# Attention graph network on one core: last layer's row scaling and stores, one-hot operands of 128 columns, early rows read one by one

### What does this kernel compute?

```python
def _layernorm(x, axis=-1, eps=1e-05):
    m = jnp.mean(x, axis=axis, keepdims=True)
    v = jnp.var(x, axis=axis, keepdims=True)
    return (x - m) / jnp.sqrt(v + eps)

# first layer
Z = jnp.matmul(X, W)
msg = Z[edge_src] * edge_vals[:, None]
agg = jax.ops.segment_sum(msg, edge_dst, num_segments=X.shape[0])
return jax.nn.relu(agg)

# second layer, four blocks
y = _cond_layer_norm(x, cond, s1_w[i], s1_b[i], b1_w[i], b1_b[i])
y = _sparse_attention(y, src, dst, wq[i], bq[i], wk[i], bk[i], wv[i], bv[i], wo[i], bo[i])
x = x + y
y = _cond_layer_norm(x, cond, s2_w[i], s2_b[i], b2_w[i], b2_b[i])
y = jax.nn.relu(y @ m_w1[i] + m_b1[i]) @ m_w2[i] + m_b2[i]
x = x + y

# fourth layer
for h in range(Ws.shape[0]):
    Wx = x @ Ws[h] + Wb[h]
    s = Wx[v_tgt] @ a_w[h, :d] + Wx[v_src] @ a_w[h, d:] + a_b[h]
    s = jax.nn.leaky_relu(s, negative_slope=0.2)
    alpha = _segment_softmax(s, v_tgt, n)
    outs.append(jax.ops.segment_sum(alpha[:, None] * Wx[v_src], v_tgt, num_segments=n))
return jnp.stack(outs, axis=1).reshape(n, -1)

x = _layernorm(x + _L0_gnn_ref(x, ...))
...
x = _layernorm(x + _L3_gnn_ref(x, ...))
```

### What was edited?

In the first layer the one-hot source rows are 1256 columns long, each product takes 128 of them as weights at the old stride of 125, and the output region covers 128 partitions. In the second layer the output bias has a buffer of its own, loaded at the last head's step 4; the four early rows are read one tile at a time at steps 1, 2, 6 and 7, and GpSimd adds the bias to them between its weight splits; the exponential's table step writes a spare value and is not waited for. In the fourth layer the statistics of the first 448 columns are taken during the last head and behind it, the last copy is split over ScalarE and VectorE, the second half is turned back into another bank, the standard deviations are computed by halves, even row tiles are scaled on VectorE and odd ones on ScalarE, and each pair of row tiles is stored as rows 0 to 111 and 112 to 124 (ROW_PARTS).

```diff
@@ -18,6 +18,7 @@
 TILES = NODES // TILE
+REACH = -(-(NODES - TILE + 128) // 8) * 8
 ETILES = EDGES // TILE
@@ -77,7 +78,7 @@
         ids = place("node_ids", [128, WIDE], F16)
-        onehot = place("onehot_source", [128, SETS, NODES], BF16)
+        onehot = place("onehot_source", [128, SETS, REACH], BF16)
         station = place("onehot_band", [128, 2, SETS, SPAN, BAND], BF16)
@@ -151,7 +152,7 @@
         def region(b):
-            return psum[0:TILE, (b % 2) * 3 * BANK:(b % 2) * 3 * BANK + TILES * SPAN * BAND]
+            return psum[:, (b % 2) * 3 * BANK:(b % 2) * 3 * BANK + TILES * SPAN * BAND]
@@ -315,7 +316,7 @@
                 dve.wait_ge(band_copied, b + 1)
-                view = region(b).rearrange("p (j k d) -> p j k d", k=SPAN, d=BAND)[:, :, 1:SPAN, :]
+                view = region(b)[0:TILE].rearrange("p (j k d) -> p j k d", k=SPAN, d=BAND)[:, :, 1:SPAN, :]
                 v.tensor_reduce(weight_src[0:TILE, :, b * BAND:(b + 1) * BAND], view.rearrange("p j k d -> p j d k"),
@@ -381,7 +382,7 @@
                                             ALU.is_equal).then_inc(band_half, 1)
-                        v.tensor_scalar(onehot[0:TILE, k, :], ids[0:TILE, 0:NODES], cols[0:TILE, 0, bass.ds(t + k, 1)], None,
+                        v.tensor_scalar(onehot[0:TILE, k, :], ids[0:TILE, 0:REACH], cols[0:TILE, 0, bass.ds(t + k, 1)], None,
                                         ALU.is_equal).then_inc(oh_ready, 1)
@@ -445,7 +446,7 @@
                     at = (b % 2) * 3 * BANK + k * BANK
-                    pe.matmul(psum[0:TILE, at:at + 2], zero[:, 0:TILE], zero[:, 0:2], start=True, stop=True, skip_group_check=True)
+                    pe.matmul(psum[:, at:at + 2], zero[:, :], zero[:, 0:2], start=True, stop=True, skip_group_check=True)
@@ -453,7 +454,7 @@
                     for k in range(TILES):
-                        mm = pe.matmul(region(b)[:, k * 128:(k + 1) * 128], onehot[0:TILE, q, k * TILE:(k + 1) * TILE],
+                        mm = pe.matmul(region(b)[:, k * 128:(k + 1) * 128], onehot[0:TILE, q, k * TILE:k * TILE + 128],
                                        station[0:TILE, bass.ds(at, 1), q, :, :].rearrange("p a k j -> p (a k j)"),
@@ -603,7 +604,7 @@
                 act.wait_ge(oh_free, SETS * end + SETS)
-                view = region(b).rearrange("p (j k d) -> p j k d", k=SPAN, d=BAND)
+                view = region(b)[0:TILE].rearrange("p (j k d) -> p j k d", k=SPAN, d=BAND)
                 nc.scalar.activation(count_src[0:TILE, :, b * BAND:(b + 1) * BAND], view[:, :, 0, :], ACT.Copy).then_inc(band_copied, 1)
@@ -664,6 +665,7 @@
         self.tiny = place("log_floor", [128, 1], F32)
+        self.spare = place("exponential_of_one", [128, 1], F32)
         self.stats = place("norm_stats", [128, 2, 6], F32)
@@ -749,6 +751,7 @@
         v_l = place("values_low", [128, TILES, DIM], BF16)
+        out_bias = packer(nc, VALUES_AT + TILES * DIM * 2)("output_bias_row", [128, HEADS1, 2 * HDIM1], F32)
         hidden = packer(nc, VALUES_AT)("hidden_rows", [128, 2, CHUNKS, 250], F32)
@@ -779,7 +782,7 @@
         x_spilled = sem("x_spilled")
-        x_early = sem("x_early")
+        x_early = [sem(f"x_early_{k}") for k in range(EARLY // 2)]
         x_back = [sem(f"x_back_{k}") for k in range((TILES - EARLY) // 2)]
@@ -803,7 +806,6 @@
         exped = sem("exped")
-        exp_own = sem("exponential_table")
         inverted = sem("inverted")
@@ -839,6 +841,7 @@
         COUNT_PIECES = ((0, 2), (2, 6), (6, TILES))
+        EARLY_AT = {1: 0, 2: 1, 6: 2, 7: 3}
@@ -959,6 +962,11 @@
                 sp.dma_start(out[:, :], v[b:b + 1, :].broadcast_to([128, DIM])).then_inc(bias_loaded, 16)
+
+            def output_bias(b):
+
+                sp.wait_ge(bias_loaded, 16 * (3 * b + 1))
+                sp.dma_start(out_bias[:, :, 0:HDIM1], bo[b:b + 1, :].broadcast_to([128, DIM]).rearrange("p (c n) -> p c n", c=HEADS1)).then_inc(bias_loaded, 16)
@@ -1009,18 +1017,21 @@
                             weight(b, 14 + (i == 5), rows_of(wo, b, 2 + (i == 5)))
-                        if h == HEADS1 - 1 and i == 7:
+                        if h == HEADS1 - 1 and i == 8:
                             weight(b, 16, rows_of(m1, b, 0))
-                        if h == HEADS1 - 1 and i == 8:
-                            sp.wait_ge(qk_done, 40 * b + 40)
-                            bias_row(slot_row[attended_slot(b)], bo, b, 3 * b + 1)
+                        if h == HEADS1 - 1 and i == 4:
+
+                            sp.wait_ge(pv_done, 40 * b + 10 * (HEADS1 - 1))
+                            output_bias(b)
                         if h == 0 and i == 2:
                             condition(b, ((s2, sb2), (t2, tb2)), 1)
-                        if h == HEADS1 - 1 and i == 3:
-                            sp.wait_ge(proj_prod, 24 * b + 24)
-                            sp.wait_ge(x_spilled, 96 * b + 96)
+                        if h == HEADS1 - 1 and i in EARLY_AT:
+                            t = EARLY_AT[i]
+                            if t == 0:
+                                sp.wait_ge(proj_prod, 24 * b + 24)
+                                sp.wait_ge(x_spilled, 96 * b + 96)
                             for a, z in ROW_PARTS:
-                                sp.dma_start(early[a:z], kept[a:z, 0:EARLY]).then_inc(x_early, 16)
+                                sp.dma_start(early[a:z, t:t + 1], kept[a:z, t:t + 1]).then_inc(x_early[t // 2], 16)
@@ -1088,21 +1099,22 @@
             pool.wait_ge(w_ready, 2)
+            def with_output_bias(b, t):
+
+                if t == 0:
+                    pool.wait_ge(bias_loaded, 48 * b + 32)
+                if t < EARLY and t % 2 == 0:
+                    pool.wait_ge(x_early[t // 2], 64 * b + 64)
+                if t >= EARLY and t % 2 == 0:
+                    pool.wait_ge(x_back[(t - EARLY) // 2], 32 * b + 32)
+                kept = kept_rows(t).rearrange("p (c n) -> p c n", c=HEADS1)
+                nc.gpsimd.tensor_tensor(kept, kept, out_bias[0:TILE, :, 0:HDIM1], ALU.add).then_inc(x_biased, 1)
+
             def between(bp):
...
                     first, second = slot_weights[scored_slot(b)], slot_weights[attended_slot(b)]
-
-                    def with_output_bias(t):
-
-                        if t == 0:
-                            pool.wait_ge(bias_loaded, 48 * b + 32)
-                            pool.wait_ge(x_early, 32 * b + 32)
-                        if t >= EARLY and t % 2 == 0:
-                            pool.wait_ge(x_back[(t - EARLY) // 2], 32 * b + 32)
-                        kept = kept_rows(t)
-                        nc.gpsimd.tensor_tensor(kept, kept, slot_row[attended_slot(b)][0:TILE, :], ALU.add).then_inc(x_biased, 1)
@@ -1112,16 +1124,14 @@
-                    for t in range(EARLY):
-                        with_output_bias(t)
                     for i in range(2):
...
                     for t in range(EARLY, 6):
-                        with_output_bias(t)
+                        with_output_bias(b, t)
                     for i in range(2, 4):
...
                     for t in range(6, TILES):
-                        with_output_bias(t)
+                        with_output_bias(b, t)
                     for t in range(7):
@@ -1181,8 +1191,12 @@
                     if i == 15:
+                        for t in range(2):
+                            with_output_bias(b, t)
                         pool.wait_ge(qk_done, 40 * b + 40)
                     split(b, i, high[:, i - 12, :], low[:, i - 12, :])
+                for t in range(2, EARLY):
+                    with_output_bias(b, t)
             between(LAYERS1 - 1)
@@ -1452,8 +1466,7 @@
                 between(b - 1)
-                nc.scalar.activation(fx.mass[0:1, 0, 0:1], fx.ones[0:1, 0:1], ACT.Exp).then_inc(exp_own, 1)
-                act.wait_ge(exp_own, b + 1)
+                nc.scalar.activation(fx.spare[0:1, :], fx.ones[0:1, 0:1], ACT.Exp)
                 act.wait_ge(x_spilled, 96 * b + 96)
@@ -1935,6 +1948,11 @@
         part = place("output_part", [128, 2, HALF, HDIM3], F32)
+        row_stats = place("output_row_stats", [128, TILES, 2, 6], F32)
+        row_moments = place("output_row_moments", [128, TILES, 2], F32)
+        row_std = place("output_row_stds", [128, TILES], F32)
+        row_rstd = place("output_row_scales", [128, TILES], F32)
+        row_shift = place("output_row_shifts", [128, TILES], F32)
         x_t = packer(nc, TURNED_AT)("nodes_turned", [128, CHUNKS, NODES], F32)
@@ -1952,10 +1970,12 @@
         offset_ready, scored, exped, pv = sem("offsets_ready"), sem("scored"), sem("exped"), sem("weighted")
-        out_copied, back = sem("weighted_copied"), sem("weighted_turned_back")
+        out_copied, last_copied, back = sem("weighted_copied"), sem("last_weighted_copied"), sem("weighted_turned_back")
         part_own, parted, joined = sem("part_or_row_scale_step"), sem("parts_ready"), sem("nodes_joined")
```

(92 more changed lines are left out.)

### What does the profiler show before the change?

The page is one execution under the profiler, slowest core; times in us unless marked ns, Lnnn a source line. Parts: engine busy times, 40 slices in busy tenths (PEclk is TensorE's granted clock), DMA queues, the critical chain, the costliest instruction groups (busy, mean ns, idle before and its releaser), DMA issues. The chain is left out here.

```text
span 2312.5 us, 39812 instructions
## 1 busy us (share of the span) xinstructions
PE 2082.5 (90%) x15006; PEld 1625.6 (70%) x15006; DVE 1573.0 (68%) x3095; ACT 955.7 (41%) x1446; POOL 656.9 (28%) x488
## 2 busy tenths in 40 slices
PE   5999979899899999899999899999798996888883
PEld 5999947788788888788888788888685553333331
DVE  6779754778664778664778664778755035899974
ACT  0222213666333666333666333666330032144452
POOL 0000015300554200553200454200340000278883
PEclk8999989999999999999999899999999997999997
DMA  2000042789711688711788711688965100000001
GB/s 74 24 24 35 24 143 63 130 142 150 156 44 53 126 146 147 158 47 50 128 144 146 159 40 57 116 147 144 187 145 122 37 9 22 0 1 1 1 0 45
DMA packets 488367, 195.82 MB, mean 85 GB/s; under 512 B 441289, under 2 KB 457673, under 8 KB 488181
## 3 DMA queue, kind: packets, MB, share of 16 engines
q1 hardware_dynamic: 488181, 193.31, 41.2%
HBM read 62.94 MB, written 25.45 MB: 38 GB/s over the span
## 5 line engine op out<-in xcount | busy, mean ns | idle before, releaser
L718 PE MATMUL psum<-turned_probability_parts,values_high 125*128 125x125 bf16 x1600 | 281.8, 222 | 57.8 <-DMA turned_probability_parts<-probability_parts 28.7
L919 DVE CUSTOM_DVE_ANT_0 probabilities<-psum,counts 125x1250 f32<-125x1250 f32 x160 | 233.6, 1460 | 125.8 <-PE psum L720 125.3
L1467 ACT ACTIVATE probabilities<-probabilities,row_peaks 125x1250 f32<-125x1250 f32 x160 | 214.4, 1340 | 182.2 <-DVE row_peaks L923 182.2
L720 PE MATMUL psum<-turned_probability_parts,values_low 125*128 125x125 bf16 x1600 | 281.4, 222 | 0.0
L719 PE MATMUL psum<-turned_probability_parts,values_high 125*128 125x125 bf16 x1600 | 280.9, 221 | 0.0
L1667 DVE SCALAR_TENSOR_TENSOR probability_parts<-probabilities,row_masses,probability_parts 125x1250 bf16<-125x1250 f32 x160 | 248.4, 1553 | 20.2 <-ACT probability_parts L1479 18.5
L2004 POOL TENSOR_TENSOR logs_and_shifts<-logs_by_source,target_shifts_spread 125x1250 f32<-125x1250 f32 x80 | 208.1, 2618 | 106.4 <-ACT target_shifts_spread L2139 65.2
L1479 ACT ACTIVATE probability_parts<-probabilities,row_masses 125x1250 bf16<-125x1250 f32 x160 | 214.0, 1338 | 48.0 <-DVE row_masses L931 34.6
L718 PEld LDWEIGHTS psum<-turned_probability_parts,values_high 125*128 125x128 bf16 x1600 | 159.0, 99 | 81.4 <-issue 73.9
L2245 PE MATMUL psum<-probabilities_turned,values_and_ones 125*65 125x512 f32 (+1 forms) x480 | 192.5, 546 | 22.8 <-ACT probabilities_turned L2156 12.4
L703 ACT ACTIVATE norm_std<-norm_moments,norm_eps 125x1 f32<-125x1 f32 x120 | 35.2, 294 | 314.0 <-DVE norm_moments L699 313.9
(11 more groups left out here) (327 smaller groups left out, 5061.9 us busy)
## 6 DMA issues: line engine op xcount, KB each, us to landing
weight_stage<-in_L_gnn_m_w SPq DMA_DIRECT2D x32, 256.0 KB, 2.8
block_inputs_kept<-nodes SPq DMA_DIRECT2D x8, 896.0 KB
counts_kept<-counts_by_target_rows SPq DMA_DIRECT2D x10, 625.0 KB, 3.2
logs_kept<-counts SPq DMA_DIRECT2D x1, 5468.8 KB
nodes<-block_inputs_kept SPq DMA_DIRECT2D x12, 448.0 KB
turned_probability_parts<-probability_parts SPq DMA_TRANSPOSE x320, 3.6
counts_by_target<-counts_kept SPq DMA_DIRECT2D x2, 2187.5 KB
logs_by_source<-logs_kept SPq DMA_DIRECT2D x1, 4375.0 KB
```

The source lines that it names most:

```text
L718: pe.matmul(out, lh, rh, start=first, stop=False, skip_group_check=True)
L720: return pe.matmul(out, ll, rh, start=False, stop=last, skip_group_check=True)
L919: dve.tensor_tensor_reduce(prob[0:TILE, T % 2, :], scores, fx.count_src[0:TILE, i, 0:NODES], scale, MASKED, ALU.add, ALU.max, p[:, 0:1]).t ...
L1467: nc.scalar.activation(prob[0:TILE, T % 2, :], prob[0:TILE, T % 2, :], ACT.Exp, bias=fx.peak[0:TILE, T % 2, 1:2], accum_out=fx.mass[0:TILE ...
```

### What were the times without the change?

| | |
|---|---|
| time, median of three (lowest to highest) | 2313.96 us (2309.75 to 2316.66) |
| profiled execution, time and span | 2314.35 us, 2312.5 us |
| TensorE, VectorE, ScalarE, GpSimd busy | 2082.5 (90%), 1573.0 (68%), 955.7 (41%), 656.9 (28%) us |
| mean granted TensorE clock | 0.960 |
| VectorE busy, 160 to 200 us and 200 to 240 us | 37.94 and 35.96 of 40 us |
| 27 products with 128-column bf16 weights, first and last start | 606.08 us, 607.50 us |
| median weight load of those products | 99 to 100 ns |
| transfers busy, 560 to 580 us | share 0.91, 167 GB/s |
| wait of VectorE L1606 for GpSimd L1105 | 10.8 us, 4 times |
| last attention product's copy (L2146) | 2276.16 us, for 1.22 us |
| first and last output store issued | 2289.7 us, 2296.6 us |
| bytes stored at the end | 2.56 MB, first seen between 2290.4 and 2291.5 us |
| last row scaling (L711) | 2296.01 us, for 0.55 us |
| row-part spill of block inputs near 1410 us | share 0.99 at its peak, 268 to 341 GB/s |

### Faster or slower?

New time over old: 0.9816, so faster.

The changed kernel takes 2272.09 us (2268.11 to 2274.44) against 2311.86 us (2309.09 to 2316.66) for the kernel before: a ratio of 0.9816, 95% interval 0.9802 to 0.9829, some 40 us less.

The account below looks back on a forecast made before the run. Three stretches each had their own limit: the output store's drain, TensorE's one-hot products, and one large read ahead of the second layer's transposing transfers. Savings of 18 + 8 + 11 = 37 us gave 2277 us, between 2264 and 2290.

Parts of the forecast that it names:

- The end: Last layer's output: faster scaling and stores in row parts at about 310 GB/s end the kernel near 2294 us, saving 18 us.
- Both terms: At the output: first row pair ready at about 2283.5 us; storing 2.56 MB takes 8.3 us instead of some 20.5 us.
- The one-hot products: First layer's edge one-hots: 128-column weights bring products from 61.7 to 54.6 ns apart, up to 13 us; VectorE caps it at 8 us.
- The early rows: Second layer's last heads: single reads instead of 1 MB, plus earlier bias addition, save 2.5 to 3 us on each of four layers, 11 us.
- The bias addition ahead of time: Second layer: bias that the first residual row waits for (10.8 us in four layers) is added earlier; counted within the 11 us.
- The way to a slower kernel: Single reads lose 3 us per layer, unaligned 128-column slices 13 us on the edges: about 2321 us; chance of slower 0.01.

### Why was the prediction right, and which of its terms were mis-sized?

**The sum.** The forecast was 2277 us, between 2264 and 2290, faster; measured were 2272.09 us, 39.8 us below the kernel before where 37 us were foretold. The main cause is the end of the kernel: the output store in whole 125-row transfers used a third of the DMA engines. With that store alone cut into rows 0 to 111 and 112 to 124, the kernel before went from 2313.5 to 2301.2 us. Next come the early-row reads (16.3 us in the last heads' steps), the 128-column weights (8.5 to 9 us) and the shorter way from the last product to the first store (6.7 us).

**The end: foretold 18 us, found 18.6 us.** The prediction said that the last scaled row at 2296.56 us is followed only by a store at 125 GB/s and a DMA share of 0.33, that row parts reach the whole set of engines, and that the end moves to 18 us earlier. The changed kernel stores at a share of 0.92 and 296 GB/s. Both terms were nearly right. From the last product's copy to the first rows ready to store the prediction had 7.3 us, and the first store was issued after 6.8 us (13.5 us before). From there to the end it had 1.8 and 8.3 us, 10.1 us together, and measured were 11.0 us (22.8 us before). So the row parts give 11.9 us and the shorter scaling 6.7 us. Each was also run alone: row parts in the kernel before gave 12.0 us, but the new scaling with whole 125-row stores only 2.2 us. There too the first store came 6.7 us earlier, but five whole stores of two row tiles took 27.4 us, 4.6 us longer than the three large ones before. The Trainium skill, "DMA: Bandwidth & Descriptors", section "Why a DMA increments its semaphore by 16 and not by 1", says that a copy is spread over the largest number of engines, up to 16, that divides the slowest dimension above one of both its sides. By that rule, as an estimate, 125 rows get 5 engines, a share of 0.31, and 112 rows get all 16; the traces agree with 0.32 to 0.33 and 0.92.

**The one-hot products: foretold 8 us, found 8.5 to 9 us, from other terms.** The prediction took 61.7 ns for the distance between products with 125-column weights and 54.6 ns for those of 128 columns, called that 13 us for 2200 products and let VectorE cap it at 8 us. The size of this step failed twice. The difference over 2200 products is 15.6 us; 13 us is what the 1768 products in the window from 80 to 280 us give. And 61.7 ns was busy time over count, which holds the modelled length of each group's last product, while 54.6 ns was read from starts. Start to start it is 57.8 ns before and 54.9 ns after, and 2200 x 2.9 ns are 6.4 us. A term that the prediction did not have is the clearing of the PSUM banks: three products ahead of each of the 40 bands, 0.26 us before and 0.15 us after, 4.4 us. The sum of 10.8 us is above the 8.5 us that arrived. VectorE does cap the gain, as foretold, but in the first 71 us and not from 160 to 200 us. In the first 71 us TensorE waited for the one-hots 13.4 us before and 16.6 us after and came out only 0.4 us ahead; from 160 to 200 us it is busy throughout in both traces. That 8 us met 8.5 us is therefore in part luck: a distance that was too large stood in for a term that was missing. With 125-column weights put back in the one-hot and the clearing products and the longer one-hot rows kept, the kernel took 2281.9 us and the last one-hot product started at 279.0 us instead of 270.3 us, so the width is the cause; the split between the two kinds of products is an estimate from the distances. The Trainium skill, "TensorE: Matmul & The Clock Gate", section "Weight-path perf modes — Fast Weight Load (FWL) and DoubleRow", says that weights that are not FP32 load faster when there are exactly 128 columns; the trace agrees, 98 ns against 138 ns, and also shows how little of it reaches the distance between products, where loads already overlap.

**The early rows: foretold 11 us, found 16.3 us in the heads, of which 12 to 13 us are left at the end of the kernel.** The mechanism was as the prediction had it: one read of 1 MB goes ahead of the transfers that turn the probabilities, and VectorE stands idle behind; the traces add that ScalarE's next part waits for its buffer (3.8 us in the first block) and TensorE for the turned probabilities (4.7 us). Single reads at steps 1, 2, 6 and 7 brought the last five steps of a head from 25.0 to 20.9 us on average. The prediction put 2.5 to 3 us on each block, about half of VectorE's two idle stretches of 5.4 us together, with no more reason than that TensorE is busy throughout; this term was too small. In three of the blocks 4.0 to 4.8 us came through, in one 3.3 us. It also left out TensorE's clock: behind its idle time of 3.6 to 4.7 us the mean granted clock from step 37 to step 39, the last of a block's 40, was 0.87, 0.74, 0.74 and 0.86, a mix of its two levels (1.00 is 2.4 GHz, 0.50 is 1.2 GHz), and it is 1.00 in all four blocks after the change; how much of the 16.3 us that makes, no run separates. With the one read put back at step 3 and all else of the change kept, the kernel took 2292.4 us, 20.3 us more, and the steps 97.6 us in sum instead of 83.7 us. Four single reads issued together at step 3 gave 94.8 us, so most of it is the spreading over steps; whether a read delays the turning transfers by its place in the queue or by the DMA engines that it takes, no run separates. The 12 to 13 us are what the 39.8 us leave when the first layer's 8.5 us and the end's 18.6 us are taken off. Some 4 us of what the heads gained are thus not seen; stretches of equal work differ by up to 2 us between traces, and no run tells more.

**The bias addition ahead of time.** The prediction named the 10.8 us for which the first residual rows waited on GpSimd, and added that TensorE is busy throughout. The wait vanished, VectorE's waits for TensorE grew from 56.4 to 62.9 us, and the stretch from the last step of a block to the first of the next stayed at 478 us in three blocks; the kernel before with only its stores cut has 476 us there. That part of the change is worth nothing that can be seen, though no run put it back alone.

**The way to a slower kernel** would have needed 128-column slices at a stride of 250 bytes that load slower than 125 columns, and single reads that cost 3 us a block. The loads became 40 ns shorter at that stride, and the reads gained.

### What carries over to other kernels?

Look at the DMA share of a lone large transfer: 0.33 with nothing else running is a transfer on a third of the engines, and cutting 125 rows into 112 and 13 gave 12 us with no other work. Bulk reads that are not urgent belong between the small transfers that a pipeline waits for, one piece per step: here the spreading was worth 11.1 of 13.9 us. Look at TensorE's granted clock behind a stall too: after some 4 us of idle time it was lower here, so a stall may cost more than its length, though no run separates the two. Compare distances between instructions start to start, and do not set busy time over count against them.

### What did the runs show that was not expected?

Five whole stores of two row tiles were slower than three large ones for the same 2.56 MB: 112 to 118 GB/s for most of the time against 125, and at the end 4 us with a share of 0.05 at 21 GB/s, so that from the first store issued to the end it was 27.4 us instead of 22.8 us. Why is not shown.

A weight load that is 40 ns shorter moved products only 2.9 ns closer, but clearing products, whose moving side has two columns, came from some 0.26 to 0.15 us for three, which suggests that the load shows where the product is too short to hide it.

The same large read does not cost the same each time: with one read at step 3, the step from 37 to 38 took 10.01, 5.03, 9.29 and 9.04 us in the four blocks. What spared the second one is not shown.
